# Post-norm decoder layer on one core: order of the turns and of the reciprocal in self-attention, and the last eight row tiles' layer norm moved into the feed-forward stage

### What is the reference?

```python
def _layernorm(x, axis=-1, eps=1e-05): ...
# self-attention: b=4, s=512, 32 query heads and 8 key heads of 32, rope, causal
scores = jnp.einsum('bkgqd,bkmd->bkgqm', qg, k) / np.sqrt(HEAD_DIM)
scores = jnp.where(causal, scores, -jnp.inf)
attn = jax.nn.softmax(scores, axis=-1)
out = jnp.einsum('bkgqm,bkmd->bkgqd', attn, v)
...
return out @ Wo
# cross-attention: 64 context rows a batch, 32 query heads and 8 key heads of 128
scores = jnp.einsum('blkgd,bmkd->bkglm', q, k_) * scale
attn = jax.nn.softmax(scores, axis=-1)
o = jnp.einsum('bkglm,bmkd->blkgd', attn, v).reshape(B, L, NHEAD * HDIM)
return o @ Wo + bo
# feed-forward: a base matrix, and eight gated experts of rank 16
base = jnp.einsum('bsd,od->bso', x, W_base) + b_base
gate_logits = jax.nn.softmax(xf @ W_gate.T, axis=-1)
thresholds = jax.nn.sigmoid(xf @ W_thr.T + b_thr) * MAX_THRESHOLD
...
h = jnp.einsum('nd,erd->ner', xf, A)
moe = jnp.einsum('ner,ne,eor->no', h, weights, B) * SCALING
# the layer
x = _layernorm(x + self_attention(x))
x = _layernorm(x + cross_attention(x, ctx))
x = _layernorm(x + feed_forward(x))
```

### Which lines change?

In self-attention PE turns the first part of the next head ahead of the first scores, and the second part behind them. DVE takes the reciprocal of the sums of the head three ahead, behind both low parts of the step, instead of that of the head two ahead behind the first search; ahead of the loop it takes the first three instead of the first two.

At the end of cross-attention, the second half of `acc` is no longer measured, normalised and stored. `acc` stays in SBUF into the feed-forward stage: there DVE measures its eight tiles (four before the first tile's step, four within it), ACT takes the root, DVE the reciprocal and the offset, POOL normalises all eight behind its first two tiles' bias sums, and SP stores them behind the load of tile 2, ahead of that of tile 3. The low parts of the feed-forward weights are made by POOL (k 0 to 3) and DVE (k 4 to 7, behind its last adds) instead of POOL alone.

```diff
--- before.py
+++ after.py
@@ -510,9 +510,9 @@
             def step(n, lap, parity):
                 for j in range(GQ):
                     ahead = lambda u: score(n + 1, 1 - parity, lap + parity, j, u)
+                    turn_p(n + (j + 1) // GQ, (j + 1) % GQ, 0)
                     ahead(0)
-                    for part in range(2):
-                        turn_p(n + (j + 1) // GQ, (j + 1) % GQ, part)
+                    turn_p(n + (j + 1) // GQ, (j + 1) % GQ, 1)
                     ahead(1)
                     mix(n, parity, j, (0, 1))
                     ahead(2)
@@ -604,7 +604,7 @@
             for j in range(GQ):
                 for u in range(UNITS):
                     find_lowest(0, j, u)
-                if 1 <= j < GQ - 1:
+                if j:
                     invert(0, j - 1)
             stage_v_lo(0)
             for part in range(2):
@@ -612,10 +612,10 @@
             with dve.Fori(0, NG) as n:
                 for j in range(GQ):
                     find_lowest(n + 1, j, 0)
-                    invert(n + (j + 2) // GQ, (j + 2) % GQ)
                     split_lo(n + (j + 1) // GQ, (j + 1) % GQ, 0)
                     find_lowest(n + 1, j, 1)
                     split_lo(n + (j + 1) // GQ, (j + 1) % GQ, 1)
+                    invert(n + (j + 3) // GQ, (j + 3) % GQ)
                     if j == 2:
                         stage_v_lo(n + 1)
                     find_lowest(n + 1, j, 2)
@@ -857,7 +857,7 @@
                 nc.gpsimd.tensor_copy(k_twice[:, :, r, :], kvT[:, 0:XKV, :].rearrange("p h (b m) -> p (h b) m", b=B)).then_inc(doubled, 1)
 
 
-def cross_attend(nc, c, x1, x1_bo, wqT, wo, kvT, qbias, x2, xT, wq_raw, w6, w6_raw, wf, w6_ready):
+def cross_attend(nc, c, x1, x1_bo, wqT, wo, kvT, qbias, x2, acc, xT, wq_raw, w6, w6_raw, wf, w6_ready):
 
 
 
@@ -872,12 +872,12 @@
     OJ = D // BANK
     BG = GL // 2
     BU = 2 * BG * XPAIRS
+    W6_POOL = KD // 2
     with ExitStack() as ctx:
         sb = lambda n, s, d=F32: ctx.enter_context(nc.sbuf_tensor(n, s, d))
         pb = lambda n: [ctx.enter_context(nc.psum_tensor(f"{n}{i}", [P, BANK], F32)) for i in range(2)]
         sem = lambda n, credit=0: c.semaphore("p5_" + n, credit)
         two = lambda n, credit=0: [sem(f"{n}{s}", credit) for s in range(2)]
-        acc = sb("acc", [P, HT, D])
         x_st = sb("x1_st", [P, 2, D])
         with ExitStack() as before_split:
             wo_raw = before_split.enter_context(nc.sbuf_tensor("xwo_raw", [P, 2, D], F32))
@@ -963,9 +963,8 @@
                 sp.wait_ge(scored[b], XPAIRS * HALVES)
             for k in range(KD):
                 sp.dma_start(w6_raw[:, k, :], wf[k * P:(k + 1) * P, :]).then_inc(wf_loaded[k], 16)
-            store(HALVES - 1, (0, 2, 1, 3))
             for j in range(HT // 2):
-                sp.wait_ge(stored[j], 16 * HALVES)
+                sp.wait_ge(stored[j], 16 * (HALVES - 1))
 
         @block.tensor
         def _(pe):
@@ -1125,11 +1124,6 @@
                 act.wait_ge(measured, 2 * HT * hf + 2 * HT)
                 nc.scalar.activation(std[:], agg[:, :, 1], ACT.Sqrt, bias=c.eps[:]).then_inc(rooted, 1)
 
-            def normalise(hf, t):
-
-                act.wait_ge(shifted, hf + 1)
-                nc.scalar.activation(acc[:, t], acc[:, t], ACT.Identity, scale=rstd[:, t:t + 1], bias=offset[:, t:t + 1]).then_inc(normed[t // 2], 1)
-
             for t in range(HT):
                 split_x(0, t)
             for hf in range(HALVES):
@@ -1159,9 +1153,6 @@
                     for k in range(KD):
                         act.wait_ge(wf_loaded[k], 16)
                         nc.scalar.copy(w6[0][:, k, :], w6_raw[:, k, :]).then_inc(wf_hi, 1)
-                    root(hf)
-                    for t in range(0, HT // 2):
-                        normalise(hf, t)
 
         @block.vector
         def _(dve):
@@ -1265,9 +1256,9 @@
                     add(XPAIRS * hf + XPAIRS - 1, t)
                     if hf + 1 < HALVES:
                         split_x(hf + 1, t)
-                    else:
-                        measure(hf, t)
-            invert_root(HALVES - 1)
+            for k in range(W6_POOL, KD):
+                dve.wait_ge(wf_hi, k + 1)
+                nc.vector.tensor_tensor(w6[1][:, k, :], w6_raw[:, k, :], w6[0][:, k, :], ALU.subtract).then_inc(w6_ready, 1)
 
         @block.gpsimd
         def _(pool):
@@ -1305,14 +1296,12 @@
 
                 stage_v(XPAIRS * hf, 0, hf)
                 pairs(pool, hf, step)
-            for k in range(KD):
+            for k in range(W6_POOL):
                 pool.wait_ge(wf_hi, k + 1)
                 nc.gpsimd.tensor_tensor(w6[1][:, k, :], w6_raw[:, k, :], w6[0][:, k, :], ALU.subtract).then_inc(w6_ready, 1)
-            for t in range(HT // 2, HT):
-                normalise(HALVES - 1, t)
-
-
-def feed_forward(nc, c, x2, w6, b_base, b_thr, lora_b, out):
+
+
+def feed_forward(nc, c, x2, acc, w6, b_base, b_thr, lora_b, out):
 
 
 
@@ -1336,6 +1325,8 @@
         NMAX, TOT, EXPZ, ITOT, EXPZ1, SIG, THR, WSUM, WS1, IWS = range(10)
         stats, agg = sb("stats3", [P, 2, D // BANK, 6]), sb("agg3", [P, 2, 2])
         std, rstd, cell = (sb(n, [P, 2]) for n in ("std3", "rstd3", "cell3"))
+        acc_stats, acc_agg = sb("acc_stats", [P, HT, D // BANK, 6]), sb("acc_agg", [P, HT, 2])
+        acc_std, acc_rstd, acc_offset, acc_cell = (sb(n, [P, HT]) for n in ("acc_std", "acc_rstd", "acc_offset", "acc_cell"))
         ps = ctx.enter_context(nc.psum_tensor("ffn_ps", [P, 2, 3, BANK], F32))
         x_ps = ctx.enter_context(nc.psum_tensor("x2T_ps", [P, BANK], F32))
         h_ps = ctx.enter_context(nc.psum_tensor("hwT_ps", [P, BANK], F32))
@@ -1345,6 +1336,8 @@
         summed, gate, raised = two("summed"), two("gate"), two("raised")
         weighed, h_turned, h_hi, h_split = two("weighed"), two("h_turned"), two("h_hi"), two("h_split")
         mixed, based, added, measured, rooted, inverted, finished, stored = (two(n, {"added": 1, "stored": 16}.get(n, 0)) for n in ("mixed", "based", "added", "measured", "rooted", "inverted", "finished", "stored"))
+        acc_measured, acc_rooted, acc_inverted = sem("acc_measured"), sem("acc_rooted"), sem("acc_inverted")
+        acc_normed, acc_stored = [sem(f"acc_normed{j}") for j in range(HT // 2)], [sem(f"acc_stored{j}") for j in range(HT // 2)]
         block = ctx.enter_context(nc.Block())
         CR = 1
 
@@ -1373,7 +1366,17 @@
             sp.dma_start(bb[:], b_base.partition_broadcast(P)).then_inc(b_loaded, 16)
             sp.dma_start(nthr[:, 0:1], b_thr.partition_broadcast(P)).then_inc(b_loaded, 16)
             sp.dma_start(eb_raw[:], lora_b).then_inc(e_loaded, 16)
-            with sp.Fori(0, NT // 2 - 1) as i:
+            load(0, 1)
+            load(1, 0)
+            for j in range(HT // 2):
+                sp.wait_ge(acc_normed[j], 2)
+                at = (NT - HT + 2 * j) * P
+                sp.dma_start(x2[at:at + 2 * P, :].rearrange("(t p) n -> p t n", p=P), acc[:, 2 * j:2 * j + 2]).then_inc(acc_stored[j], 16)
+            load(1, 1)
+            load(2, 0)
+            for j in range(HT // 2):
+                sp.wait_ge(acc_stored[j], 16)
+            with sp.Fori(2, NT // 2 - 1) as i:
                 load(i, 1)
                 load(i + 1, 0)
             load(NT // 2 - 1, 1)
@@ -1387,7 +1390,17 @@
                 pool.wait_ge(added[s], i + CR)
                 nc.gpsimd.tensor_tensor(x_b[:, s], x_in[:, s], bb[:], ALU.add).then_inc(x_based[s], 1)
 
-            tiles(pool, step)
+            def normalise_acc(t):
+                pool.wait_ge(acc_inverted, 2)
+                nc.gpsimd.tensor_scalar(acc[:, t], acc[:, t], acc_rstd[:, t:t + 1], acc_offset[:, t:t + 1], ALU.mult, ALU.add).then_inc(acc_normed[t // 2], 1)
+
+            step(0, 0)
+            step(0, 1)
+            for t in range(HT):
+                normalise_acc(t)
+            with pool.Fori(1, NT // 2) as i:
+                step(i, 0)
+                step(i, 1)
 
         @block.tensor
         def _(pe):
@@ -1474,6 +1487,10 @@
                 act.wait_ge(finished[s], i + 1)
                 act.dma_start(out[bass.ds(i * 2 * P + s * P, P), :], z[:, s]).then_inc(stored[s], 16)
 
+            def root_acc():
+                act.wait_ge(acc_measured, 2 * HT)
+                nc.scalar.activation(acc_std[:], acc_agg[:, :, 1], ACT.Sqrt, bias=c.eps[:]).then_inc(acc_rooted, 1)
+
             def step(i, s, last=False):
                 if not last:
                     split_x(*after(i, s, 1), 0)
@@ -1481,6 +1498,8 @@
                     split_h(*after(i, s, -1))
                 if not last:
                     split_x(*after(i, s, 1), 1)
+                if first(i, s):
+                    root_acc()
                 raise_gates(i, s)
                 if not first(i, s):
                     root(*after(i, s, -1))
@@ -1568,13 +1587,28 @@
                 dve.wait_ge(inverted[s], i + 1)
```

(21 more changed lines are left out.)

### Where does the old version spend its time?

One profiled execution on the slowest core, in us unless ns is written; L12 is line 12 of the kernel. 1 busy time (PEld: TensorE's weight loads), 2 busy tenths in 40 slices (PEclk: granted clock), 3 DMA queues, 4 the chain that ended last, 5 costly groups with the idle time before them and its releaser, 6 DMA issues. The chain is left out here.

```text
span 2426.8 us, 39421 instructions
## 1 busy us (share of the span) xinstructions
PE 2273.7 (94%) x12370; PEld 1917.6 (79%) x12370; DVE 1642.6 (68%) x2929; ACT 1082.4 (45%) x2422; POOL 984.3 (41%) x1093
## 2 busy tenths in 40 slices
PE   8999799999999799688999999988999999949997
PEld 7888677777777688577888888877888888739997
DVE  4765488888888644206777777796777777734554
ACT  3221399999999400015344344443433443422332
POOL 3563277777777766102222222214222222241110
PEclk9999899999999899889999999999999999979999
DMA  5443344444444233534211212235111212231111
GB/s 180 152 137 98 108 120 134 99 103 99 99 99 101 78 147 147 175 112 166 69 69 69 69 69 69 86 105 191 69 69 69 69 69 69 89 129 52 69 69 52
DMA packets 135191, 244.24 MB, mean 101 GB/s; under 512 B 50304, under 2 KB 59520, under 8 KB 135136
## 3 DMA queue, kind: packets, MB, share of 16 engines
q1 hardware_dynamic: 128224, 218.36, 28.9%
q10 hardware_dynamic: 6912, 25.17, 2.6%
HBM read 170.07 MB, written 56.62 MB: 93 GB/s over the span
## 5 line engine op out<-in xcount | busy, mean ns | idle before, releaser
L1203 DVE TENSOR_TENSOR acc<-o_ps,acc 128x512 f32<-128x512 f32 x512 | 342.4, 687 | 111.3 <-PE o_ps L1035 94.6
L629 POOL TENSOR_TENSOR probs<-probs,share 128x128 f32<-128x128 f32 (+3 forms) x520 | 358.0, 720 | 126.5 <-DVE share L598 126.5
L1299 POOL TENSOR_TENSOR xp<-xp,xshare 128x512 f32<-128x512 f32 x64 | 66.8, 1044 | 638.9 <-DVE xshare L1192 638.9
L1102 ACT CAST uh<-gu_ps 64x512 fp32r<-64x512 f32 x256 | 148.9, 582 | 308.9 <-PE gu_ps L995 305.7
L548 ACT ACTIVATE probs<-sc,low 128x128 f32<-128x128 f32 (+3 forms) x524 | 276.6, 545 | 0.0
L602 DVE TENSOR_TENSOR pTl<-tp,pTh 128x512 fp32r<-128x512 f32 (+1 forms) x258 | 212.8, 825 | 63.8 <-ACT pTh L553 49.8
L1178 DVE TENSOR_TENSOR ul<-gu_ps,uh 64x512 fp32r<-64x512 f32 x256 | 176.2, 688 | 79.1 <-ACT uh L1102 77.3
L1035 PE MATMUL o_ps<-uh,xpTh 128*128 128x512 f32 x512 | 208.4, 407 | 12.8 <-DVE acc L1203 12.8
L1005 PE MATMUL s_ps<-x1Th,gh 128*128 128x512 f32 x512 | 208.1, 406 | 1.5 <-DVE x1Tl L1209 1.5
L1288 POOL TENSOR_TENSOR xwol<-xwo_raw,xwoh 128x512 fp32r<-128x512 f32 x128 | 161.6, 1294 | 117.4 <-ACT xwoh L1096 117.4
L1005 PE MATMUL s_ps<-x1Th,gl 128*128 128x512 f32 x512 | 202.4, 395 | 0.0
(11 more groups left out here) (193 smaller groups left out, 5380.0 us busy)
## 6 DMA issues: line engine op xcount, KB each, us to landing
wq_raw<-in_wqT_dram SPq DMA_DIRECT2D x32, 1024.0 KB, 4.8
xwo_raw<-in_xa_wo_dram SPq DMA_DIRECT2D x32, 1024.0 KB, 4.9
qT<-qs SPq DMA_DIRECT2D x396, 64.0 KB, 1.8
x_raw<-in_xT_dram SPq DMA_DIRECT2D x32, 256.0 KB, 3.6
qs<-qk_hi SPq DMA_DIRECT2D x32, 256.0 KB, 2.0
qs<-qk_lo SPq DMA_DIRECT2D x32, 256.0 KB, 2.0
rest<-both SPq DMA_DIRECT2D x64, 128.0 KB, 2.2
attended<-both SPq DMA_DIRECT2D x64, 128.0 KB, 2.3
```

The lines of the kernel that those rows point to most:

```text
L629: nc.gpsimd.tensor_tensor(s, s, share[:, j, q:q + 1].to_broadcast([P, PW[q]]), ALU.mult).then_inc(shared, 1)
L1203: nc.vector.tensor_tensor(a, o_ps[j][:], a, ALU.add).then_inc(added[j], 1)
```

### How long did it take before?

| | before |
|---|---|
| time, median of 3 (lowest, highest) | 2430.47 us (2429.93, 2431.40) |
| the profiled execution | 2428.48 us, span 2426.8 us |
| granted TensorE clock, mean | 0.974 |
| PE busy | 2273.7 us, 94% |
| PE weight load | 1917.6 us, 79% |
| DVE busy | 1642.6 us, 68% |
| ACT busy | 1082.4 us, 45% |
| POOL busy | 984.3 us, 41% |

### Did it help?

New time over old: 0.9736, so faster.

The changed kernel takes 2366.14 us (median of four runs, 2363.75 to 2368.97); before takes 2430.34 us (median of four). The ratio is 0.9736, 95% interval 0.9719 to 0.9752: 64 us less, 2.6% faster. The profiled execution after took 2367.06 us, with a span of 2365.3 us.

What follows compares the result with a forecast made beforehand. The prediction held that waits in a ring, with no engine full, set self-attention's pace, and that normalising and stores held the feed-forward boundary; 25 + 18 = 43 us less gave 2387 us, range 2374 to 2405.

Steps and rivals of the forecast that it cites:

- the first ring: Self-attention: PE's scores, turns and ACT's rounding and exponentials wait in a circle; turning the first part ahead of the scores opens it.
- POOL's lead of about 1 us: Self-attention: the reciprocal one head ahead gives POOL about 1 us more lead, which the earlier turns use up.
- Its slow case: Self-attention: turns put first wait for POOL at every head, 0.3 us more each, 38 us, giving 2450 us; slower: chance 0.02.
- self-attention term: Self-attention: both edits there were estimated to save 25 us.
- 36 us of listed waits: Self-attention: PE's removable waits, 25.5 us for scores plus 8.9 us on POOL over 480 us, scaled to the 506 us stage.
- one more switch between turns and scores: Self-attention, PE: this cost, with POOL still close behind, left an estimate of 25 us from the 36 us.
- ACT's work as the bound, 42 us: Self-attention: ACT's 14.5 us of work in a 15.8 us lap limits the gain over 32 laps to 42 us.
- The end of cross-attention, 20 us less 2: Feed-forward boundary: first load issues near 2138 instead of 2158.24, 20 us; feed-forward losses could take 2; net 18 us.
- The mixes without statistics: End of cross-attention: the last eight mixes, freed of 1.28 us or more a tile, end 9 to 10 us earlier, near 2130.
- The gap behind the last mix: Feed-forward boundary: mixes end near 2130, DVE's four low parts at 1.45 us each about 2137, first load issues near 2138.
- The 2 us of losses in the feed-forward stage: First feed-forward tiles: DVE's 12 us of statistics, a table load and 4 MB of stores could cost PE 2 us.

### Why the direction was right and the gain was larger than the range held

**The main cause.** Self-attention ran as two rings, and the two edits open both. In the first, PE's first scores waited for ACT's last exponential, the turns stood behind the scores, ACT's rounding of the turned probabilities behind the turns, and the next exponentials behind the rounding. In the second, POOL waited for a reciprocal that DVE took only behind the search of those scores. With both edits a lap of four heads fell from 15.80 to 14.30 us, the stage from 526.6 to 479.7 us, and with these edits alone the kernel took 2383.6 us, 47.5 us less than before. Neither edit does it by itself: with PE's new order alone the kernel took 2548.8 us, 118 us more, as every head then took 4.87 us around the second ring; with the earlier reciprocal alone it took 2415.6 us, 15.5 us less, and three of four heads stayed at 3.76 us in the first ring. The end of cross-attention adds to this: with its edits alone the kernel took 2410.9 us, 20.3 us less, as the feed-forward stage no longer waits for the last normalising and stores.

**The mechanism of self-attention: right.** The prediction named the first ring and said that the earlier turns would use up POOL's lead of about 1 us. The run with the order alone shows how much hung on that lead. Its slow case, turns that wait for POOL at every head, is what happened there: 118 us, where 38 us had been put on it. With the earlier reciprocal it did not happen.

**The size of the self-attention term: the step that failed.** The prediction put 25 us where 46.9 to 47.5 us came. It called 36 us of listed waits all that PE could shed, and took 11 us off for one more switch between turns and scores and for POOL close behind. The base of 36 us was too small, and the cost of the switch was a gain.

First, the listed waits of a matmul engine aren't all of its stops. A matmul's record runs on past the start of the next one (0.28 us from 599.91, with the next start at 599.95), and covers part of a gap. These are the starts around one wait for POOL in the timeline of before:

```profile
600.15 0.23 PE L477 MATMUL sc<-maskb,identb 128*128 128x128 bf16 x1
...
600.68 1.31 PE L490 MATMUL tp<-ident,probs 128*128 128x128 f32 x10 [0.30 <-POOL probs L629]
...
604.41 0.23 PE L477 MATMUL sc<-maskb,identb 128*128 128x128 bf16 x1
...
604.48 1.26 PE L490 MATMUL tp<-ident,probs 128*128 128x128 f32 x10
```

Where nothing was waited for, the turns start 0.07 us behind the mask; here they start 0.53 us behind it. The stop is 0.46 us, and 0.30 us is listed. Another head of the lap lost 0.21 us in the same place (608.17 to 608.45), 0.13 us behind POOL's end at 608.32, with nothing listed. So turns that waited for POOL cost 0.67 us a lap, 21 us a stage, where 9 us were listed. The four first scores of a lap started 0.29 us behind the last mix, against 0.11 us for the turns that follow it after the change, another 0.7 us a lap; these waits are listed on the weight loads, at 0.21 us each, and were not understated. The stops came to about 1.4 us a lap, 45 us a stage, instead of 36 us. The starts were all in the timeline of before: two of its heads took 4.27 and 4.01 us and the other two 3.76. The Trainium skill (Perfetto Trace Analysis, section "Tensor Engine Instruction (MATMUL, LD_WEIGHTS)") says that a matmul's end in a profile is estimated from its size. These starts agree with that, since the listed 0.30 us understates the 0.46 us.

Second, the switch cost nothing: the first scores and the turns of a head took 1.55 us from start to start before (603.95 to 605.50) and 1.46 us after (566.27 to 567.73). That is 0.09 us less a head, some 11 us over 128 heads, where a cost had been put. The other half of the deduction did come: four heads of 3.49 us would make a lap of 13.96 us, and it takes 14.30, as one head in four waits for a late POOL; that is another 11 us. The two cancel, so the gain is the 45 us of stops and a little more. With 1.2 us less of POOL work a lap (all but 8 columns of POOL's merge left out) the lap fell by only 0.08 us, so POOL is late there mostly because its reciprocal is; the timelines point to extra jobs of ACT ahead of it.

**ACT's work as the bound, 42 us: wrong as a bound.** The gain went some 5 us beyond it. It was taken from ACT's busy time, 14.5 us a lap. That time holds the tails of instructions that nothing overlapped. In the timeline of before a rounding of 0.59 us at 605.13 is followed at 605.61, so back to back it costs 0.48 us. Each of three idle spells a lap shows the tail of the instruction ahead of it in full, some 0.15 us (0.23 us where 0.09 is usual from start to start, 0.62 where 0.47 is). Without these tails ACT's work is about 14.0 us a lap, and it would have allowed 58 us, not 42. The Trainium skill (ScalarE: Activation LUTs, section "What ACT_TABLE_LOAD costs") puts the overlap of back-to-back ACTIVATEs at about 93 ns; these starts agree, with 0.11 us.

The busy time after misleads in the same way. It is 14.30 of 14.30 us a lap, but the starts show pauses of 0.23 and 0.05 us in a lap:

```profile
563.09 0.35 ACT L548 ACTIVATION_READ_ACCUMULATOR probs<-sc,low 128x1 f32 x1
563.41 0.59 ACT L553 CAST pTh<-tp 128x512 fp32r<-128x512 f32 x1
```

The first of these is otherwise followed after 0.09 us. So the lap of 14.30 us lies some 0.3 us above what ACT needs, 14.0 us, and what PE needs, 13.96 us (four of its fastest heads). That ACT is close to the floor is shown by a kernel with two more copies a lap on it: they take 0.47 us each from start to start, 30 us in all, and made self-attention 25 us longer.

**The end of cross-attention, 20 us less 2: right in total, wrong in two parts that cancel.** This part alone made the kernel 20.3 us faster. The mixes without statistics were to end 9 to 10 us earlier; cross-attention to its last mix took 5.6 us less. A tile went from 2.79 us from add to add (2136.83 to 2139.62) to 1.75 us (2088.82 to 2090.57), which is 1.04 us less and not the whole 1.45 us of its statistics (2121.44 to 2122.89), as adds and mixes now wait for one another (DVE 0.37 us a tile for the mix). The gap behind the last mix fell by 13.6 us instead of about 11: the four subtractions on DVE took 5.20 us instead of 5.8 and began 0.7 us behind the mix instead of about 1, the first load was issued 0.5 us behind them instead of about 1, and it was 3.3 us from its issue to PE's start (2097.57 to 2100.86) instead of the 4.2 us of before (2158.24 to 2162.47). The 2 us of losses in the feed-forward stage did not come: it took 264.4 us against 264.3.

**What the prediction couldn't name.** The projections between the stages, whose code is the same, took 3.3 us more in the trace of after. Some 3 us of it are a stretch of small matmuls at a lower granted clock, which other kernels with the same edits did not show to that extent: see the last section.

### What carries over to other kernels?

Price a loop by the starts of the same instruction from turn to turn, and compare its fastest turns with its slowest; a list of waits gives the names of the releasers, but on a matmul engine it can understate the stops, and busy time overstates what an engine with idle gaps needs. Where several engines form rings, follow every ring that a moved instruction is part of: an order that opens one ring can tighten another, and here the half of the change that looks like its core costs 118 us without the other half. Work that closes a stage behind a barrier (normalising, stores) can be nearly free in the next stage, if that stage is bound by another engine: here the feed-forward stage, bound by PE, took 264.4 us with it and 264.3 without.

### What did the runs show of the hardware?

- **Small matmuls ran at different granted clocks from run to run.** 64 matmuls of 4 columns close the context projection. In the trace of before they ran at a granted clock of 0.82 and took 8.4 us; in that of after 0.59 and 11.4 us, about 3 us of the projections' 3.3. Both levels, 1.2 and 2.4 GHz, occur within the stretch: PE had been at 1.00 in the stretch before it in both traces. From the first start to the last the stretch took 8.2 us in the trace of before, 11.2 us in that of after and in that with only the end of cross-attention changed, and 9.5 us in the five others. Two of those five have all edits of the change (in one ACT makes two more copies a lap, in the other POOL's merge adds only 8 columns), so the edits don't decide it; why the clock differs is open.

```profile
1071.30:1079.70 8.40, 8.39 (x63) 8.30 (x63) 0.00 (x0) 0.47 (x1) 0.00 (x0) 0.82 0.01 2
```

```profile
1026.00:1037.40 11.40, 11.33 (x63) 11.24 (x62) 0.00 (x0) 0.51 (x2) 0.00 (x0) 0.59 0.01 1
```

The first is the window of that stretch in the trace of before, the second in that of after; the clock is the third number from the end.

- **Some tiny DVE instructions got up to six times longer beside POOL.** In the first feed-forward tile after, POOL normalises eight tiles (2122.03 to 2131.5), and DVE's three gate instructions on 8 columns, 0.22 to 0.23 us each in the second tile, took 0.58, 1.15 and 1.00 us; one on a single column took 0.94 instead of 0.16 us, and other instructions on one column stayed at 0.14 to 0.16 us:

```profile
2122.03 9.49 POOL L1395 TENSOR_SCALAR acc<-acc,acc_rstd,acc_offset 128x1024 f32<-128x1024 f32 x8 [12.98 <-DVE acc_offset L1598]
```

```profile
2124.48 1.15 DVE L1557 TENSOR_SCALAR weights<-gates,gate_cols 128x8 f32<-128x8 f32 x1
...
2138.76 0.23 DVE L1557 TENSOR_SCALAR weights<-gates,gate_cols 128x8 f32<-128x8 f32 x1
```

In the trace of before, where POOL has nothing to do at that point of the first tile, the same instruction takes 0.23 us:

```profile
2185.40 0.23 DVE L1538 TENSOR_SCALAR weights<-gates,gate_cols 128x8 f32<-128x8 f32 x1
```

The stage is bound by PE there, and its length did not change (264.4 us against 264.3). The Trainium skill (SBUF — State Buffer, section "SBUF: two separate sides") describes a port pair that DVE and GpSimd share as an exclusive lock, held for a whole instruction. The 1.15 us agree with that, as one POOL instruction of this kind takes 1.19 us (9.49 us for eight); that it is a lock and not another cause beside POOL's work is not shown by a run here.
